# Expert layer of a twelve-layer decoder kernel, from all experts on all tokens to rows sorted by expert

## The edit

`layer2` computes only the two chosen experts of each token. Tokens are taken in two groups of two batches. For each group the kernel ranks the eight gate values of each token, computes with small matmuls the place of each of its 2048 (token, expert) rows in a list sorted by expert in which each expert begins at a multiple of 128 rows, and GpSimd writes the normed rows there, in DRAM, with 16 indexed DMAs of 128 rows each. The lists, padded to 23 tiles of 128 rows for each group, are cleared during the first layer. The 46 tiles are loaded, turned by TensorE, and each runs through its expert in plain fp32: four gate, four up and four down matmuls of 128 columns. SyncE reads the number of a tile's expert from SBUF into a register and loads that expert's weights and first bias (about 790 KB) into one of four slots. Each result tile is stored to DRAM; after the last tile of a group GpSimd fetches the two rows of each token with 16 indexed DMAs, VectorE mixes them by the token's weights, and TensorE turns them back and adds the second bias. The load of all expert weights at the program's start is gone.

```diff
+EXPERT_GROUPS = ((0, 1), (2, 3))
+SORTED = (max(len(g) for g in EXPERT_GROUPS) * 2 * S + 8 * (P - 1)) // P
...
+        @block.gpsimd
+        def _(pool):
+            zeros = k.big[:, 0:SORTED * D]
+            nc.gpsimd.memset(zeros, 0.0).then_inc(s["zeroed"], 1)
+            pool.wait_ge(s["zeroed"], 1)
+            for rows in k.sorted_rows:
+                pool.dma_start(rows.rearrange("(n p) d -> p n d", p=P), zeros.rearrange("p (n d) -> p n d", d=D)).then_inc(k.cleared, 16)
...
-    G, C, J, PAIRS, R, LAG, FIRST_WEIGHED, WS = 8, 4, 32, B // 2, 3, 3, 18, 4
-    units = [(pair, j, b) for pair in range(PAIRS) for j in range(J) for b in (2 * pair, 2 * pair + 1)]
...
+    G, C, SLOTS, FOUR, W_COLS = 8, 4, 4, 4, 12 * P + 8
+    blocks = [[TB * b + i for b in group for i in range(TB)] for group in EXPERT_GROUPS]
+    limits = [(len(bs) * 2 * P + G * (P - 1)) // P for bs in blocks]
+    firsts = [sum(limits[:g]) for g in range(len(EXPERT_GROUPS) + 1)]
+    N, NB = firsts[-1], max(len(bs) for bs in blocks)
+    group_of = lambda n: max(g for g in range(len(EXPERT_GROUPS)) if firsts[g] <= n)
+    turns = -(-N // FOUR)
+    MIX_AT = {firsts[g + 1] + 13 + 5 * i: b for g, group in enumerate(EXPERT_GROUPS[:-1]) for i, b in enumerate(group) if firsts[g + 1] + 13 + 5 * i < N - 1}
+    last = [b for b in range(B) if b not in MIX_AT.values()]
...
+        tile = lambda n: k.big[:, sl(n, P)]
+        ring = lambda n: k.big[:, N * P + n % SLOTS * W_COLS:][:, 0:W_COLS]
+        found = lambda t, i: k.big[:, N * P + SLOTS * W_COLS + (t * 2 + i) * P:][:, 0:P]
...
         @block.sync
...
-            sp.wait_ge(s["turned"], 1)
...
-            for q in range(groups):
...
-                sp.dma_start(rep[:, q % R * 2 * S:][:, 0:2 * S], table[e:e + 1, tokens].broadcast_to([P, 2 * S])).then_inc(s[f"rep_{q % R}"], 16)
+            def fetch(n):
+                g = group_of(n)
+                sp.wait_ge(s["mapped"], g + 1)
+                after(sp, s["down"], n - SLOTS + 1)
+                row = sp.value_load(first_row[0:1, n:n + 1], min_val=0, max_val=(G - 1) * P)
+                sp.dma_start(ring(n), k.ap["experts"][bass.ds(row, P), :]).then_inc(s[f"w_{n % SLOTS}"], 16)
+
+            def bring(g):
+                sp.wait_ge(s[f"scattered_{g}"], 16 * 2 * len(blocks[g]))
+                for lo, hi, loaded in ((0, FOUR, "x_first"), (FOUR, limits[0], "x_in_0")) if g == 0 else ((0, limits[g], f"x_in_{g}"),):
+                    dst = k.big[:, (firsts[g] + lo) * P:(firsts[g] + hi) * P].rearrange("p (n d) -> p n d", d=D)
+                    sp.dma_start(dst, rows_in[g][lo * P:hi * P, :].rearrange("(n p) d -> p n d", p=P)).then_inc(s[loaded], 16)
+
+            sp.dma_start(b2[0:G, :], k.ap["expert_bias"]).then_inc(s["bias_in"], 16)
+            sp.wait_ge(k.cleared, 16 * len(EXPERT_GROUPS))
+            for n in range(SLOTS - 1):
+                fetch(n)
+            bring(0)
+            fetch(SLOTS - 1)
+            for n in range(N):
+                if n == 10 and len(EXPERT_GROUPS) > 1:
+                    bring(1)
+                if n + SLOTS < N:
+                    fetch(n + SLOTS)
+                g = group_of(n)
+                sp.wait_ge(s["evicted"], n + 1)
+                sp.dma_start(rows_out[g][sl(n - firsts[g], P), :], out[:, sl(n % 4, P)]).then_inc(s[f"stored_{n % 4}"], 16)
...
         @block.gpsimd
         def _(pool):
-            split_weights(nc, k, pool, s, wh, wl, J, PAIRS, 16, WS)
...
+            pool.wait_ge(k.cleared, 16 * len(EXPERT_GROUPS))
+            for g, bs in enumerate(blocks):
+                pool.wait_ge(s["placed"], g + 1)
+                for t in bs:
+                    pool.wait_ge(s["normed"], t // TB + 1)
+                    for i in range(2):
+                        nc.gpsimd.indirect_dma_start(out=rows_in[g], out_offset=bass.IndirectOffsetOnAxis(where[:, i * NT + t:][:, 0:1], 0), in_=y[:, sl(t, P)], in_offset=None).then_inc(s[f"scattered_{g}"], 16)
+            for g, bs in enumerate(blocks):
+                for slot in range(4):
+                    pool.wait_ge(s[f"stored_{slot}"], 16 * len(range(slot, firsts[g + 1], 4)))
+                for t in bs:
+                    for i in range(2):
+                        nc.gpsimd.indirect_dma_start(out=found(t, i), out_offset=None, in_=rows_out[g], in_offset=bass.IndirectOffsetOnAxis(where[:, i * NT + t:][:, 0:1], 0)).then_inc(s[f"got_{t // TB}"], 16)
...
+            def score(g):
+                pe.wait_ge(s["cg_ready"], 1)
...
+                    mm = nc.tensor.matmul(small[g][:, sl(t, G)], x[:, sl(t, P)], cg[:, :], start=True, stop=True)
...
+            def place(g):
...
+                nc.tensor.matmul(spots[g][:, 0:(n + 1) * G], k.w["key_later"], oh[g][:, :], start=True, stop=False)
+                for i in range(n):
+                    later = oh[g][:, sl(i, G)].unsqueeze(1).broadcast_to([P, n - i, G])
+                    mm = nc.tensor.matmul(by8(spots[g][:, (i + 1) * G:(n + 1) * G]), k.ones, later, start=False, stop=i == n - 1)
...
+            def turn(q):
+                after(pe, s["laid"], q)
+                for n in range(FOUR * q, min(FOUR * q + FOUR, N)):
+                    pe.wait_ge(s["x_first" if n < FOUR else f"x_in_{group_of(n)}"], 16)
+                    mm = nc.tensor.transpose(k.ps[4][:, sl(n % FOUR, P)], tile(n), k.ident)
+                mm.then_inc(s["turned"], 1)
+
+            def inner(n):
+                q = n // FOUR
+                pe.wait_ge(s["laid"], q + 1)
+                pe.wait_ge(s[f"w_{n % SLOTS}"], 16 * (n // SLOTS + 1))
+                rows = xt[:, q % 2 * S + n % FOUR * P:][:, 0:P]
+                after(pe, s["silu"], C * (n - 1))
+                for c in range(C):
+                    mm = nc.tensor.matmul(gate_bank(n)[:, sl(c, P)], ring(n)[:, sl(c, P)], rows, start=True, stop=True)
+                mm.then_inc(s["gate"], 1)
+                after(pe, s["hidden"], C * (n - 1))
+                for c in range(C):
+                    mm = nc.tensor.matmul(up_bank(n)[:, sl(c, P)], ring(n)[:, sl(C + c, P)], rows, start=True, stop=True)
+                mm.then_inc(s["up"], 1)
+
+            def down(n):
+                pe.wait_ge(s["hidden"], C * (n + 1))
+                after(pe, s["evicted"], n - 1)
+                for c in range(C):
+                    mm = nc.tensor.matmul(down_bank(n), h(n, c), ring(n)[:, sl(2 * C + c, P)], start=c == 0, stop=c == C - 1)
+                mm.then_inc(s["down"], 1)
+
+            def flip(b):
+                pe.wait_ge(s["weighed"], [b in group for group in EXPERT_GROUPS].index(True) + 1)
+                after(pe, s["flat"], b)
+                for i in range(TB):
+                    mm = nc.tensor.transpose(k.ps[7][0:G, sl(i, P)], w8[:, sl(TB * b + i, G)], k.ident)
+                mm.then_inc(s["flipped"], 1)
+
+            def join(b):
+                pe.wait_ge(s["mixed"], b + 1)
+                pe.wait_ge(s["flat"], B)
+                pe.wait_ge(s["bias_in"], 16)
+                after(pe, s["done"], b)
+                nc.tensor.matmul(k.ps[7], b2[0:G, :], w8t[0:G, sl(b)], start=True, stop=False)
+                for i in range(TB):
+                    mm = nc.tensor.matmul(k.ps[7][:, sl(i, P)], o[:, b % 2 * S + i * P:][:, 0:P], k.ident, start=False, stop=i == TB - 1)
+                mm.then_inc(s["joined"], 1)
...
+                for b in group:
+                    centre(b)
...
+            for g in range(len(EXPERT_GROUPS)):
+                place(g)
+            pe.wait_ge(s["placed"], len(EXPERT_GROUPS))
+            pe.wait_ge(s["normed"], B)
+            turn(0)
+            for n in range(N + 1):
+                if n % FOUR == 1 and n // FOUR + 1 < turns:
+                    turn(n // FOUR + 1)
...
-                    if n < 2:
-                        pe.wait_ge(s["ln"], 2 * (n + 1))
-                    pe.wait_ge(s["w_low"], n // 2 + 1)
-                    pe.wait_ge(s["y_low"], units[n][2] + 1)
-                    after(pe, s["silu"], n - 1)
...
-                    after(pe, s["h"], n - 1)
...
-                    three(nc, sums(q, m % 2), (part(wh, m, 2), part(wl, m, 2)), (hh, hl), sl(m % 3), j % C == 0, j % C == C - 1).then_inc(s["down"], 1)
+                    inner(n)
+                if n:
+                    down(n - 1)
+                if n in (2, 4, 6, 8):
+                    flip(n // 2 - 1)
+                if n - 1 in MIX_AT:
+                    join(MIX_AT[n - 1])
+            for b in last:
+                join(b)
...
+            def invert(g):
+                r = mine(var, g, 1)
+                act.wait_ge(s["summed"], EXPERT_GROUPS[g][-1] + 1)
+                nc.scalar.activation(r, r, ACT.Ln, scale=1.0 / D, bias=k.eps[1e-5]).then_inc(s["rooted"], 1)
+                act.wait_ge(s["rooted"], g + 1)
+                nc.scalar.activation(r, r, ACT.Exp, scale=-0.5).then_inc(s["rs_ready"], 1)
...
+            def lay(q):
+                act.wait_ge(s["turned"], q + 1)
```

(177 more changed lines are left out.)

194 lines of the change are left out of this document (53 added, 141 removed).

## What the kernel has to compute

```python
def _layernorm(x, axis=-1, eps=1e-05):
    m = jnp.mean(x, axis=axis, keepdims=True)
    v = jnp.var(x, axis=axis, keepdims=True)
    return (x - m) / jnp.sqrt(v + eps)
...
    def _L0_ffn_ref(x, gate_w, gate_b, w1, b1, w2, b2):
        import jax, jax.numpy as jnp
        import numpy as np
        D_MODEL = 128
        NUM_EXPERTS = 8
        TOP_K = 2
        B, S = (1, 256)
        gate_logits = jnp.einsum('bsd,de->bse', x, gate_w) + gate_b
        weights, indices = jax.lax.top_k(gate_logits, TOP_K)
        weights = jax.nn.softmax(weights, axis=-1)
        h = jnp.einsum('bsd,edh->ebsh', x, w1) + b1[:, None, None, :]
        xh, gh = jnp.split(h, 2, axis=-1)
        act = jax.nn.silu(gh) * xh
        out_e = jnp.einsum('ebsf,efd->ebsd', act, w2) + b2[:, None, None, :]
        out_e = jnp.transpose(out_e, (1, 2, 0, 3))
        sel = jnp.take_along_axis(out_e, indices[..., None], axis=2)
        return jnp.sum(sel * weights[..., None], axis=2)

...
    x = x + _L0_ffn_ref(_layernorm(x, axis=-1), L0_ffn_gate_w, L0_ffn_gate_b, L0_ffn_w1, L0_ffn_b1, L0_ffn_w2, L0_ffn_b2)
```

## Where the time went without the edit

| | before |
|---|---|
| median of 3 runs | 2072.76 us |
| lowest and highest | 2064.22 and 2087.71 us |
| span of the profiled execution | 2085.2 us |
| granted TensorE clock, mean over the span | 0.944 of full speed |
| TensorE matmuls busy | 1893.0 us, 91% |
| VectorE / ScalarE / GpSimd busy | 1377.5 / 1159.0 / 893.3 us |
| first matmul of `layer2` | 159.8 us |
| first matmul of the layer after it | 447.3 us |

### Profiler output for the unedited kernel

The page is one execution under the profiler, slowest core; times in us unless marked ns, Lnnn a source line. Parts: engine busy times, 40 slices in busy tenths (PEclk is TensorE's granted clock), DMA queues, the critical chain, the costliest instruction groups (busy, mean ns, idle before and its releaser), DMA issues. The chain is left out here.

```text
span 2085.2 us, 50615 instructions
## 1 busy us (share of the span) xinstructions
PE 1893.0 (91%) x19997; PEld 1351.5 (65%) x20016; DVE 1377.5 (66%) x2443; ACT 1159.0 (56%) x2450; POOL 893.3 (43%) x1143
## 2 busy tenths in 40 slices
PE   7889999977589999999999787999999999999886
PEld 4336788854355888888888644888788866633332
DVE  4436788865955777777775335888877867734434
ACT  4556565555867666666664344555555560056553
POOL 0003444520625876767674201666666630044200
PEclk9999999999579999999999898999999998789998
DMA  6000101000004000000000042444444400000100
GB/s 293 1 1 3 61 31 41 31 1 0 1 23 151 14 24 14 23 14 23 14 23 14 22 182 56 131 130 128 128 127 130 132 21 1 1 1 1 37 1 22
DMA packets 31950, 107.00 MB, mean 51 GB/s; under 512 B 9440, under 2 KB 9568, under 8 KB 30816
## 3 DMA queue, kind: packets, MB, share of 16 engines
q1 hardware_dynamic: 30624, 103.58, 14.8%
q10 hardware_dynamic: 1088, 0.13, 0.0%
HBM read 93.67 MB, written 10.03 MB: 50 GB/s over the span
## 5 line engine op out<-in xcount | busy, mean ns | idle before, releaser
L762 PE MATMUL bank<-yh,wl 128*128 128x512 f32 x640 | 253.1, 395 | 8.5 <-DVE yl L1750 3.0
L763 PE MATMUL bank<-yl,wh 128*128 128x512 f32 x640 | 251.7, 393 | 0.0
L764 PE MATMUL bank<-yh,wh 128*128 128x512 f32 x640 | 250.9, 392 | 0.0
L2358 DVE SCALAR_TENSOR_TENSOR big<-bank,pack,big 128x256 f32<-128x256 f32 (+2 forms) x384 | 183.0, 477 | 39.0 <-ACT mask L2247 23.7
L1806 DVE TENSOR_TENSOR hl<-bank,hh 128x512 fp32r<-128x512 f32 x192 | 132.8, 692 | 64.8 <-ACT hh L1740 55.5
L2246 ACT ACTIVATE big<-bank,pack 128x256 f32<-128x256 f32 x192 | 91.4, 476 | 126.3 <-PE bank L2054 122.0
L1740 ACT ACTIVATE hh<-bank 128x512 fp32r<-128x512 f32 x192 | 114.9, 599 | 83.1 <-DVE bank L1801 80.1
L762 PEld LDWEIGHTS bank<-yh,wl 128*128 128x128 f32 x640 | 121.3, 190 | 44.0 <-issue 6.8
L896 ACT ACTIVATE a<-bank,pack 128x512 f32<-128x512 f32 x128 | 87.9, 688 | 100.1 <-PE bank L764 100.0
L1640 POOL TENSOR_TENSOR a<-a,rep 128x512 f32<-128x512 f32 x96 | 126.2, 1315 | 32.8 <-DMA rep<-routing 28.4
L754 POOL CAST wh<-big 128x384 fp32r<-128x384 f32 x64 | 58.7, 917 | 189.5 <-PE bank L764 139.8
(11 more groups left out here) (558 smaller groups left out, 4664.4 us busy)
## 6 DMA issues: line engine op xcount, KB each, us to landing
rep<-routing SPq DMA_DIRECT2D x64, 384.0 KB, 3.4
rep<-routing SPq DMA_DIRECT2D x64, 256.0 KB, 3.9
big<-in_big SPq DMA_DIRECT2D x1, 9216.0 KB, 25.5
big<-routing SPq DMA_DIRECT2D x16, 512.0 KB, 3.6
gate<-big SPq DMA_DIRECT2D x32, 256.0 KB, 2.0
z<-gate SPq DMA_DIRECT2D x16, 512.0 KB, 3.4
rep<-routing SPq DMA_DIRECT2D x64, 128.0 KB, 3.6
big<-in_big SPq DMA_DIRECT2D x1, 6144.0 KB, 34.6
```

The lines of the kernel that those rows point to most:

```text
L762: nc.tensor.matmul(out, pl, dh[:, cur], start=start, stop=False)
L763: nc.tensor.matmul(out, ph, dl[:, cur], start=False, stop=False)
L764: return nc.tensor.matmul(out, ph, dh[:, cur], start=False, stop=stop)
L2358: ins = nc.vector.scalar_tensor_tensor(out=d, in0=conv_in(i, back), scalar=weight(i, 3 - back), in1=d, op0=ALU.mult, op1=ALU.add)
```

## Expected

TensorE was taken to bound the tile loop; 40 + 164 + 8 + 31 = 243 us for the stage's 287.5, 44 us less, with 2 given back: 2072.8 - 42 = 2031 us, range 1990 to 2075.

## On the chip

New time over old: 0.9705, so faster.

| | before | after |
|---|---|---|
| median | 2080.24 us (4 runs) | 2022.72 us (4 runs, 2004.47 to 2025.27) |
| ratio | | 0.9705, 95% interval 0.9627 to 0.9783 |
| span of the profiled execution | 2085.2 us | 2023.2 us |
| `layer2`: first matmul to the first of the next layer | 159.8 to 447.3, 287.5 us | 158.2 to 388.0, 229.8 us |
| rest of the span behind it | 1637.9 us | 1635.2 us |

The kernel is faster by about 58 us, 2.8% by the medians and 3.0% by the ratio. The median before is now that of four runs; a fourth of 2094.08 us moved it from 2072.76 to 2080.24 us. A run more than 1.5% above the fastest of its kernel is left out where whole times are compared. The two profiled executions lie 62.0 us apart, and 57.7 us of that are inside the changed stage; it starts 1.6 us earlier, and the layers behind it take 2.7 us less.

A forecast was written before the change was run, and what follows sets the result against it.

The forecast's parts named there:

- The ends: Expert stage outside the tile loop: 40 us exposed ahead of the first tile, 31 us behind the last.
- the upper bound of an indexed DMA's price: Indexed scatters, estimated at 1.2 us each on GpSimd: bounded above by the 2.0 us in which a 32 KB transfer lands.
- The product's price: Tile loop: a plain fp32 product of 128x128 with 128 columns takes 0.274 us; 46 tiles take 164 us.
- TensorE alone bounds the loop: Tile loop: TensorE sets the pace at 3.57 us a tile; VectorE, ScalarE and the loads stay under it.
- The step: Tile loop's loads: 257 KB/us needed against 361 KB/us seen; 8 us added for row-load burst and slow starting clock.
- The sum: Expert stage: 40 + 164 + 8 + 31 = 243 us for 287.5, so 44 us less.
- the stalls: Tile loop: 8 us added for the burst of row loads and a slow clock at its start.
- the 2 us for a colder clock in the layer behind: Stage after the experts: a colder clock gives back 2 us of the 44 us gained.
- The way to slower: Exposed indexed DMAs: at 3.5 us instead of 1.2, 32 add 74 us, ending at 2105 us; slower by over 1% 0.11.
- the sign: Whole kernel: faster, by 42 us; chance of faster by over 1% 0.76, within 1% 0.13, slower by over 1% 0.11.

## Review

### Why the prediction was right, and which two of its terms were off

The forecast was 2031 us, and the kernel took 2022.7 us, 58 us less than the 2080.2 us before. The forecast of the gain was 42 us, from a median before of 2072.8 us in three runs.

**The main cause.** The expert stage became shorter by 57.7 us (287.5 to 229.8 us in the traces) because TensorE has less to do in it: busy for 166.5 us instead of 276.5. Each token goes through two experts instead of eight: with the padding 46 tiles of 128 rows, 5888 rows, where 2048 tokens in eight experts were 16384. With every product of the new loop issued twice and nothing else changed, the stage took 334.9 us and the kernel 2120 us in one run, more than the 2066.7 to 2093.8 us of the kernel before on the same chip. So sorting, indexed DMAs and the removed load at the start don't make the gain by themselves; TensorE's shorter work does. It shrank less than the rows did, as the new products are the dearer ones: 1200 matmuls, nearly all of 512 columns, were busy for 276.5 us before, 0.230 us each, and three of them made a product, so 0.17 us for each 128 columns; a plain fp32 product of 128 columns takes 0.222 us. What each of the two, fewer rows and plain fp32, is worth was not run apart. 52.4 us of the 110.1 us that TensorE saves are given back as idle time: it stands idle for 51 us at the two ends of the stage and 12 us in the loop, where it was 11 us in the whole stage before.

**The ends: right.** The forecast was 40 us ahead of the first tile, made of 15 for norm and ranking, 19 for sixteen indexed writes and 6 for the rest. Measured are 42.2 us: 15.6, then 20.5 and 6.1. No row of before had an indexed DMA; the estimate of 1.2 us met 1.27 us from one to the next, 0.967 us on GpSimd and 0.30 us between. Behind the last tile 31 us were forecast and 33.4 measured. That the count of indexed DMAs sets most of the ends was shown with all four batches in one group: 16 more on each side, and the two ends grew by 48.7 us, of which 8 are the longer ranking and 41 the 32 more indexed DMAs at 1.27 us. The 2.0 us in which a plain 32 KB transfer landed was named as the upper bound of an indexed DMA's price; the time from one to the next keeps it, the landing does not. An indexed write lands 2.3 us after its issue and an indexed fetch after 2.5 us, at the median. The Trainium skill, page "DMA: Bandwidth & Descriptors", section "Anatomy of one DMA — SWDGE (gpsimd) path", gives about 2.0 us for setup and completion of a DMA from GpSimd, with the time of the data on top; the landings measured here agree roughly, 0.3 and 0.5 us above it. What of that is the data and what the indices, no run here shows.

**The product's price: too high.** The forecast took 0.274 us for a plain fp32 product of 128x128 with 128 columns, as busy time over count of a group in the trace before, and from it 164 us for the tiles. Products really follow one another at 0.222 to 0.223 us, and leave two records each in the trace. The busy time of a group counts the overlap with its neighbours: eight records are listed with 1.06 us, and the next eight start after 0.89 us. The 1182 records of the loop at 0.111 us are 131 us. The Trainium skill, page "FP8 and Floating Point Precision", section "TensorE Precision Notes", says that true fp32 takes four passes; 128 columns four times at 2.4 GHz make an estimate of 0.213 us by that page, and the measured 0.222 us lies 4% above it.

**TensorE alone bounds the loop: wrong.** The step said that the 918 KB of a tile in 3.57 us, 257 KB/us, stayed under what one large load had moved, 361 KB/us, and put 8 us down for the burst of row loads and a slow start. At the real pace of 2.85 us a tile the transfers do not keep up: the loop took 153.9 us against 131 us of TensorE's pace. With the weight loads halved it took 144.4 us. With a third of the products left out it still took 146.2 us, as the DMA engines then were busy for 0.85 of it at 283 GB/s. With every product doubled TensorE waited for 0.7 us only, and the loop took 259.2 us where 2286 records at 0.111 us are 254; of these 5 us some 2 are its start at the lower clock, and the rest goes by with TensorE busy throughout, on longer products between those of the tiles. Taken off the 23 us above TensorE's pace, that leaves about 18 us that go with the transfers, waits and the lower clock behind them together. The worst single place is the load of the second group's rows, 1.5 MB in 512-byte rows in the queue of the weights: TensorE stood for 5.0 us, and then ran the 24 records of the next tile at the lower clock. From 240 to 260 us there are 106 records where full pace gives 182, 8 us lost.

**The sum.** Term by term it was 172 us for the loop against 153.9 measured. The product's price was too high by 33 us (164 against 131) and the stalls too low by 15 (8 against 23), so that the second error took back nearly half of the first; the ends were 4.6 us longer than forecast. That left the stage 13 us shorter than forecast, 229.8 us for 243. The whole time came closer than that, 8 us, by luck: the forecast was taken from a median before of 2072.8 us, 7.5 us under the later one. So 58 us less were met where 42 were forecast. Outside the stage nothing of size moved: it starts 1.6 us earlier without the 6 MB load, and the 2 us for a colder clock in the layer behind did not show. The first 212.7 us behind the stage have a granted clock of 0.80 and 641 matmul records, against 0.79 and 643 before, and all that follows the stage took 2.7 us less.

**The way to slower.** It needed 3.5 us for an indexed DMA; 1.27 us were measured. At 3.5 us the 32 of them outside the tiles would have taken 71 us more and the gain of 58 us would be gone, so the sign did hang on that number.

### What to carry to other kernels

Sorting rows by expert pays by the TensorE work it removes less the serial ends it adds: count the indexed DMAs that no tile covers and multiply by the time from one to the next. Cut the work into groups as far as the padding of each group costs less than the ends it hides; here the second group cost 31.5 us in the loop and hid 48.7 us at the ends. Take a product's price from the distance between the starts of two groups in a dense stretch, not from busy time over count; then divide the bytes of a tile by that faster pace, since a kernel that streams its weights meets the transfer limit as soon as its products get cheap. A large load in small pieces, sent in one burst into the queue that feeds the loop, cost it about 8 us here; the same load in smaller portions was not tried.

### What the runs showed of the hardware

- An indexed DMA of 128 rows of 512 bytes holds GpSimd for 0.95 to 0.97 us, with 0.30 us to the next, whether it writes or fetches; in all five kernels with them the medians were the same within 0.004 us.
- A DMA issue on SyncE took 4.83 us instead of 0.33 us behind a load of 2944 pieces of 512 bytes. A load of 772 KB landed in 4.7 us at the median, and in 6.1 us with a third of the products left out, when tiles asked for weights faster than the transfers brought them.
- TensorE's gap of 5.0 us in the dense loop was followed by eight records in 2.05 us instead of 1.06 us, so by the 1.2 GHz level, for the 24 records of one tile.
- The same layers behind the stage took 1616.9 us in one execution and 1635.2 us in another, with a granted clock of 0.97 against 0.89 in one stretch of 260 us.
